# A transformer block with attention and top-2 experts: last attention steps, expert products and final norm rearranged

**Profile.** One profiled execution on the slowest core, in us unless ns is written; L12 is line 12 of the kernel. 1 busy time (PEld: TensorE's weight loads), 2 busy tenths in 40 slices (PEclk: granted clock), 3 DMA queues, 4 the chain that ended last, 5 costly groups with the idle time before them and its releaser, 6 DMA issues.

```text
span 450.4 us, 8220 instructions
## 1 busy us (share of the span) xinstructions
PE 370.5 (82%) x2627; PEld 324.4 (72%) x2628; DVE 348.0 (77%) x1349; ACT 267.7 (59%) x816; POOL 196.8 (44%) x214
## 2 busy tenths in 40 slices
PE   2577999999999999999999999997456668999300
PEld 0566889998998998999899899886345434888200
DVE  3767798899989989989989989976677754565176
ACT  1438878888878887887888898784000103433004
POOL 4037676852553543444445435433130027774500
PEclk9959999999999999999999999999859859999855
DMA  9895000000000000000000000000089306530053
GB/s 184 284 335 97 1 1 1 1 1 2 1 1 2 1 1 1 2 1 1 1 2 1 1 1 2 1 1 2 0 221 318 71 8 52 50 27 17 5 182 93
DMA packets 34298, 22.27 MB, mean 49 GB/s; under 512 B 15528, under 2 KB 31288, under 8 KB 34128
## 3 DMA queue, kind: packets, MB, share of 16 engines
q1 hardware_dynamic: 32016, 19.89, 16.2%
q0 software_dynamic: 1280, 1.67, 4.1%
q10 hardware_dynamic: 960, 0.20, 0.2%
HBM read 17.16 MB, written 5.57 MB: 50 GB/s over the span
## 4 chain that ended last, share of the span: by engine, by line
PE 66%; DVE 21%; DMA 4%; ACT 3%; issue 3%; SPq 1%; POOL 1%; POOLq 0%; ACTq 0%; DVEq 0%
PE banks L730 15%; PE banks L732 14%; PE banks L731 14%; PE banks L771 8%; PE banks L960 5%; PE banks L948 4%; DVE kT L1121 2%; DMA xr<-in_L_attn_x_dram 2%; DVE S L1116 2%; PE banks L892 2%; ACT S L595 1%; DVE pT L1121 1%; ACT kT L636 1%; DMA xe_sb<-h_dram,token_of 1%; PE banks L870 1%
## 5 line engine op out<-in xcount | busy, mean ns | idle before, releaser
L491 POOL TENSOR_TENSOR S<-S,rowinv 128x512 f32<-128x512 f32 x64 | 93.9, 1468 | 128.8 <-DVE rowinv L1143 128.8
L595 ACT ACTIVATE S<-S,rowmin 128x128 f32<-128x128 f32 (+1 forms) x256 | 113.6, 447 | 35.1 <-DVE rowmin L1116 35.1
L1116 DVE CUSTOM_DVE_ANT_0 S<-banks,bias_sb 128x128 f32<-128x128 f32 (+1 forms) x256 | 76.0, 353 | 17.3 <-PE banks L732 17.1
L1121 DVE TENSOR_TENSOR pT<-banks,pT 128x512 fp32r<-128x512 f32 x96 | 65.8, 685 | 6.6 <-ACT pT L608 6.2
L771 PE MATMUL banks<-ident,S 128*128 128x128 f32 x384 | 57.6, 272 | 1.7 <-DVE pT L1121 1.6
L608 ACT ACTIVATE pT<-banks 128x512 fp32r<-128x512 f32 x96 | 56.3, 587 | 3.5 <-PE banks L771 3.5
L595 ACT ACTIVATION_READ_ACCUMULATOR S<-S,rowmin 128x1 f32 x256 | 49.1, 192 | 0.0
L1121 DVE TENSOR_TENSOR kT<-banks,kT 128x512 fp32r<-128x512 f32 x64 | 43.1, 687 | 5.5 <-ACT kT L636 4.6
L636 ACT ACTIVATE kT<-banks 128x512 fp32r<-128x512 f32 x64 | 37.4, 599 | 15.7 <-PE banks L732 13.0
L771 PEld LDWEIGHTS banks<-ident,S 128*128 128x128 f32 x384 | 44.3, 140 | 2.6 <-DVE pT L1121 2.3
L1121 DVE TENSOR_TENSOR u_r<-banks,u_r 128x512 fp32r<-128x512 f32 x64 | 43.5, 680 | 3.1 <-ACT u_r L620 3.0
(11 more groups left out here) (236 smaller groups left out, 869.1 us busy)
## 6 DMA issues: line engine op xcount, KB each, us to landing
mod<-mod_dram SPq DMA_DIRECT2D x1, 2304.0 KB, 10.7
bias_sb<-band_dram SPq DMA_DIRECT2D x1, 2048.0 KB, 9.9
w_sb<-in_L_ffn_W_dram SPq DMA_DIRECT2D x1, 2048.0 KB, 13.5
y_got<-ye_dram SPq DMA_DIRECT2D x4, 512.0 KB, 5.5
ye_dram<-zeros SPq DMA_DIRECT2D x1, 1024.0 KB, 13.1
h_dram<-hn SPq DMA_DIRECT2D x1, 1024.0 KB, 7.2
ye_dram<-hn SPq DMA_DIRECT2D x1, 1024.0 KB, 9.1
out_dram<-out_sb SPq DMA_DIRECT2D x4, 256.0 KB, 2.2
```

The source lines that it names most:

```text
L491: t_(part, part, rowinv[:, r, HG * k:HG * k + HG].unsqueeze(2) .to_broadcast([P, HG, hi - lo]), op=ALU.mult).then_inc(normed, 1)
L595: nc.scalar.activation(part, part, ACT.Exp, scale=-1.0, bias=rowmin[:, r, k:k + 1], accum_out=rowsum[:, r, k:k + 1]).then_inc(expd, 1)
L1116: v.tensor_tensor_reduce(out=dst, in0=src, in1=row, scale=-1.0, scalar=3e38, op0=ALU.add, op1=ALU.min, accum_out=rowmin[:, r, col:col + 1] ...
L1121: return v.tensor_tensor(dst, src, high.bitcast(f32), op=ALU.subtract)
```

**Starting point.**

| what | us |
|---|---|
| median of 3 runs | 451.78 (451.64 to 453.49) |
| the profiled execution, its own time | 452.14 |
| its span in the trace | 450.4 |
| mean granted TensorE clock | 0.926 |
| last attention output product ends | 318.60 |
| pace of three-pass products of 256 columns in the last steps, start to start | 0.11 |
| routing begins (L1244) | 330.24 |
| filling products behind the choice of experts (L879 x30) | 334.04 to 337.42 |
| first transposed expert rows copied out (L1359) | 376.40 |
| last second product of an expert ends | 420.45 |
| first row chunk added (L1411) | 430.33 |
| last vector instruction ends | 447.78 |

**Task.**

```python
h = layernorm(x) * (1 + ca) + sa                     # x: 8 x 256 x 128
x = x + ga * attention(h)                            # 16 heads of 64, causal, relative bias
h = layernorm(x) * (1 + cb) + sb                     # 2048 rows
x = x + gb * ffn(h)

def ffn(x):                                          # 8 experts, top 2, capacity 320
    logits = x @ Wr + br
    top_vals, top_idx = top_k(logits, 2); w = softmax(top_vals)
    ...                                              # each expert keeps its 320 largest gates
    xe = x[tok]
    h1 = gelu(einsum('ech,ehf->ecf', xe, W1) + b1[:, None, :])
    y = einsum('ecf,efh->ech', h1, W2) + b2[:, None, :]
    out = zeros_like(x).at[tok].add(y * gate[..., None]) + x
    return layer_norm(out, gamma, beta)
```

**Patch.**

- Last steps of attention (34 to 36): the output products run first in steps 34 and 35, and wait for each half of `u` alone. The transpose of the last batch's output, its norm and its `h2` are all made in step 36, where they were spread over 37 to 39. The root comes from ScalarE (Sqrt) with one correcting step on DVE, where DVE made it in twelve links.
- Experts: `W1` and the gathered rows are split in high and low parts, and the first product takes three passes. The second product gives the transposed result (`W2` is the stationary side, the tokens move), ScalarE adds `b2` as a bias, and PE transposes it back, two experts later.
- End: five loads of 4, 4, 4, 2 and 2 tiles on two queues instead of four; ScalarE's root; 6 of 16 tiles are centred and scaled ahead and finished on DVE, the other 10 are normalized by ScalarE; the output is made in place.
- Buffers: the raw `W1` lies where the loaded rows will be, and the routing tables lie under `gT`, `y_sb` and `y_base`.

```diff
-    CHUNKS = ((0, 4), (4, 8), (8, 12), (12, 16))
-    ON_ACT = 3
-    OUT_ORDER = (0, 3, 1, 2)
+    CHUNKS = ((8, 10), (0, 4), (4, 8), (12, 16), (10, 12))
+    NORM_ACT, NORM_DVE = (1, 2, 0), (3, 4)
...
+        LAST_T, LAST_U, LAST_O = GROUPS - 1 + LAG_T, GROUPS - 1 + LAG_U, GROUPS - 1 + LAG_O
...
@@ scalar
+                if at == LAST_U:
+                    nc.scalar.activation(root_of_one[:, :], ident[:, 0:1], ACT.Sqrt)
...
+                if at == LAST_O:
+                    act.wait_ge(var_made, 1)
+                    nc.scalar.activation(nw2[:, 2, :], nw2[:, 0, :], ACT.Sqrt).then_inc(root_made, 1)
...
+            def y_part(e):
+                act.wait_ge(y_ready, e + 1)
+                if e >= 4 and e % 2 == 0:
+                    act.wait_ge(rows_ready, e - 2)
+                nc.scalar.activation(yT[:, e // 2 % 2, slots_of(e)], banks[:, 6, 0:CAP], ACT.Identity,
+                                     bias=b2_sb[:, e:e + 1]).then_inc(yT_copied, 1)
...
+            for s in (1, 3):
+                load_rows(act, s)
+            act.wait_ge(fin_var, 1)
+            nc.scalar.activation(nwt[:, 2, :], nwt[:, 0, :], ACT.Sqrt).then_inc(fin_root, 1)
@@ tensor
+                if at in (LAST_T, LAST_U):
+                    outputs()
...
+                if at == LAST_O:
+                    pe.wait_ge(oT_copied, B)
+                    for t in range(TPB):
+                        last = tr(banks[:, ON_LAST, t * P:(t + 1) * P], oT[:, t * P:(t + 1) * P], ident[:, :])
+                    last.then_inc(oN_ready, 1)
...
             def first(e):
-                    mm(banks[:, 2 + f, 0:CAP], w1_sb[:, e, f * P:(f + 1) * P],
-                       xeT[:, e // 2, CAP * (e % 2):CAP * (e % 2 + 1)],
-                       start=True, stop=True).then_inc(f_ready, 1)
+                    mm3(banks[:, 2 + f, 0:CAP], lambda a: w1_r[:, a, e, f * P:(f + 1) * P],
+                        lambda a: xeT[:, a, e // 2, slots_of(e)], True, True).then_inc(f_ready, 1)
             def second(e):
...
-                for k, (tile, first_row, end_row) in enumerate(y_tiles(e)):
-                    lo = tile * P + first_row - CAP * (e % 2)
-                    for f in range(FT):
-                        last = mm(banks[first_row:end_row, 6 + e % 2, k * C:(k + 1) * C],
-                                  gT[:, e % 2, f, lo:lo + end_row - first_row], w2_sb[:, e, f, :],
-                                  start=f == 0, stop=f == FT - 1)
+                for f in range(FT):
+                    pe.wait_ge(gelu_done, FT * e + f + 1)
+                    last = mm(banks[:, 6, 0:CAP], w2_sb[:, e, f, :], gT[:, e % 2, f, :],
+                              start=f == 0, stop=f == FT - 1)
+                last.then_inc(y_ready, 1)
+            def expert_out(e):
+                pe.wait_ge(yT_copied, e + 1)
+                if 1 <= e < E - 1:
+                    pe.wait_ge(y_copied, rows_of(e))
+                for k, t in enumerate(tiles_out(e)):
+                    last = tr(banks[:, rows_bank(e), k * C:(k + 1) * C], yT[:, e // 2 % 2, t * P:(t + 1) * P], ident[:, :])
+                last.then_inc(rows_ready, 1)
+            expert_in(0)
+            for e in range(E):
+                first(e)
+                if e >= 2:
+                    expert_out(e - 2)
+                if e + 1 < E:
+                    expert_in(e + 1)
+                if e >= 1:
+                    second(e - 1)
+            second(E - 1)
+            expert_out(E - 2)
+            expert_out(E - 1)
@@ vector
+                if at == LAST_O:
+                    b, xb = B - 1, xr[:, NT - TPB:, :]
...
+                    v.tensor_scalar(var, mv2[:, :, 1], EPS, None, op0=ALU.add).then_inc(var_made, 1)
+                    for t in range(TPB):
+                        last = v.scalar_tensor_tensor(t_[:, t, :], xr[:, 2 * b + t, :], mv2[:, t, 0:1],
+                                                      mod[:, b, CB, :], op0=ALU.subtract, op1=ALU.mult)
+                    last.then_inc(norm2_made, 1)
+                    h2_copy(b - 1)
+                    dve.wait_ge(root_made, 1)
+                    link(v.reciprocal(z, a))
+                    link(v.tensor_tensor(a, z, z, op=ALU.mult))
+                    link(v.scalar_tensor_tensor(a, a, -0.5, var, op0=ALU.mult, op1=ALU.mult))
+                    link(v.scalar_tensor_tensor(z, a, 1.5, z, op0=ALU.add, op1=ALU.mult))
...
+            for e in range(E):
+                dve.wait_ge(w1_high, e + 1)
+                v.tensor_tensor(w1_r[:, LO, e, :], w1_raw[:, e, :], w1_r[:, HI, e, :].bitcast(f32),
+                                op=ALU.subtract).then_inc(w1_low, 1)
...
+            centre(NORM_DVE[0])
+            merged(len(CHUNKS) - 1)
+            dve.wait_ge(fin_main, len(CHUNKS))
+            var, z, a = nwt[:, 0, :], nwt[:, 1, :], nwt[:, 2, :]
+            v.tensor_scalar(var, mv[:, :, 1], EPS, None, op0=ALU.add).then_inc(fin_var, 1)
+            centre(NORM_DVE[1])
...
+            for s in NORM_DVE:
+                for t in range(*CHUNKS[s]):
+                    last = v.scalar_tensor_tensor(hn[:, t, :], hn[:, t, :], rstd[:, t:t + 1], xr[:, t, :],
+                                                  op0=ALU.mult, op1=ALU.add)
+                last.then_inc(out_made, 1)
```

More of the change, by code:

```diff
@@ L291, in to_output, with tiles_in, tiles_out, rows_of @@
             dve.wait_ge(scaled, count)
-            nc.vector.tensor_tensor(out_sb[:, lo:hi, :], hn[:, lo:hi, :], xr[:, lo:hi, :], op=ALU.add
+            nc.vector.tensor_tensor(hn[:, lo:hi, :], hn[:, lo:hi, :], xr[:, lo:hi, :], op=ALU.add
                                     ).then_inc(out_made, 1)
[L295 to L300, removed]
+        def tiles_in(e):
+            return range(PAIR // 2 + 1) if e % 2 == 0 else range(PAIR // 2 + 1, PAIR)
+        def tiles_out(e):
+            return range(PAIR // 2) if e % 2 == 0 else range(PAIR // 2, PAIR)
+        def rows_of(e):
+            return PAIR * (e // 2) + (PAIR // 2) * (e % 2)
+        def rows_bank(e):
+            return 7 if e < E - 1 else 0
+        def slots_of(e):
+            return slice(CAP * (e % 2), CAP * (e % 2 + 1))
         def flip(ap):
@@ L664, in _, with x_part @@
             nc.scalar.activation(totals[:, 0, :], banks[:, 2, 0:P], ACT.Copy).then_inc(above_copied, 1)
+            act.wait_ge(ld_w1, 16)
             for e in range(E):
+                nc.scalar.activation(w1_r[:, HI, e, :], w1_raw[:, e, :], ACT.Copy).then_inc(w1_high, 1)
+            def x_part(e):
+                act.wait_ge(x_ready, e + 1)
+                here = tiles_in(e)
+                nc.scalar.activation(xeT[:, HI, e // 2, here[0] * P:(here[-1] + 1) * P],
+                                     banks[:, e % 2, 0:len(here) * P], ACT.Copy).then_inc(x_high, 1)
+            def y_part(e):
[4 more added lines that the diff above has]
+                                     bias=b2_sb[:, e:e + 1]).then_inc(yT_copied, 1)
+            act.wait_ge(ld_b2, 16)
+            nc.scalar.activation(root_of_one[:, :], ident[:, 0:1], ACT.Gelu)
+            x_part(0)
+            for e in range(E + 2):
+                if e >= 2:
+                    y_part(e - 2)
+                if e >= E:
+                    continue
                 for f in range(FT):
@@ L672, in _ @@
                                          bias=b1_sb[:, e, f:f + 1]).then_inc(gelu_done, 1)
-            for s, (lo, hi) in enumerate(CHUNKS[:ON_ACT]):
-                act.wait_ge(fin_stats, 1)
-                for t in range(lo, hi):
+                if e + 1 < E:
+                    x_part(e + 1)
+            nc.scalar.activation(root_of_one[:, :], ident[:, 0:1], ACT.Sqrt)
+            act.wait_ge(y_sent, 16 * PAIR * E // 2)
+            for s in (1, 3):
+                load_rows(act, s)
+            act.wait_ge(fin_var, 1)
+            nc.scalar.activation(nwt[:, 2, :], nwt[:, 0, :], ACT.Sqrt).then_inc(fin_root, 1)
+            act.wait_ge(fin_stats, 1)
+            for s in NORM_ACT:
+                for t in range(*CHUNKS[s]):
                     nc.scalar.activation(hn[:, t, :], hn[:, t, :], ACT.Identity, scale=rstd[:, t:t + 1],
@@ L791, in weighted, with outputs @@
                         lambda a: pT1[:, r, a, 2 * k:2 * k + 2, :], False, True).then_inc(u_ready, 1)
+                def outputs():
+                    if not has(at, LAG_O):
+                        return
+                    n, r, g = m - LAG_O, (at - LAG_O) % 2, (at - LAG_O) % NHG
+                    if at == LAG_O:
+                        pe.wait_ge(g_copied, 4)
+                    if g == 0 and w_at(at) >= 2:
+                        pe.wait_ge(oT_copied, w - 1)
+                    for j in range(HG):
+                        if j % 2 == 0:
+                            pe.wait_ge(u_copied, 2 * n + j // 2 + 1)
+                        last = mm3(banks[:, OB, 0:T], lambda a: G_r[:, a, HG * g + j, :], lambda a: u_r[:, a, r, j, :],
```

(129 more changed lines are left out.)

158 lines of the change are left out of this document (70 added, 88 removed).

**Predicted.** It took a DVE chain to bound attention's end, PE the experts, and singly issued stores to limit their gain. 4.7 - 0.8 + 3.0 + 2.3 = 9.2 us, rounded down a little for new waits: 443.0 us, range 439.5 to 447.0.

**Effect.** Faster: a run takes 2.2% less time than it did.

The changed kernel took 442.0 us (median, 441.48 to 443.57), the kernel before 451.71 us in the same runs: a ratio of 0.9777, 95% interval 0.9755 to 0.98, so 9.0 to 11.1 us less. Its profiled execution has a span of 440.6 us, against 450.4 us.

The account below looks back on a forecast made before the run.

Parts of the forecast that it names:

- The chain of the last batch: End of attention: DVE chain begins near 318.7 instead of 321.43 us and takes 4.3 instead of 6.3; 4.7 us won.
- A table reload behind the root: End of attention: reloading ScalarE's exponential table after its root costs 0.8 us, as 3.4 us of filling products leave no slack.
- The experts: Expert products and stores: an expert falls from 5.5 to 4.7 us, but stores issued singly limit the gain to 3.0 us.
- the 5 of the forecast: Experts: the last products would end some 5 us earlier.
- A second product: Experts: 24 instructions taking 2.9 us would cost 2.35 us, plus 0.3 for transposes back.
- a start of the first expert: Experts: a longer start, costing 0.5 us once.
- the start of the five stores: Stores after the last two experts: five, 1.29 us each, could begin near 416 instead of 419.1 us.
- The end: End stage: 1.8 us from DVE waits and passes, 0.5 from a smaller last store and first load; 2.3 us won.
- The last passes: End stage, chain to last output: DVE no longer waits for ScalarE and has fewer passes; 1.8 us won.
- The strongest way to the other side: W1 splitting (5.5 us) and table loads on the path, TensorE's clock low through the experts: 455 us; chance of slower 0.03.

**Why the prediction was right, and where its steps were off.**

The forecast was 443.0 us (439.5 to 447.0); the kernel took 442.0 us, 9.7 less than before. The main cause of the gain, its largest part, is the end of attention: with that part alone in the kernel before, it took 447.34 us against 451.44 (ratio 0.9901, so 4.5 us), and the trace has the routing 4.48 us earlier, counted from the last unchanged work. That is a little under half of the whole gain; the experts give 2.5 us and the end 1.9.

- **The chain of the last batch, forecast 4.7 us, was 4.5.** I had said that it would begin earlier, at the last half of the output products instead of behind a transpose that waited for the batch before, and that it would lose eight small links. It starts 2.53 us earlier and is 1.93 us shorter. With the root given back to DVE in twelve links the routing began 1.58 us later, so the links are shown. With the output products back at their old place the chain began 0.25 us later and the routing no later at all, so the earlier place of the products added nothing. What is left of the earlier start is the regrouping, above all the transposes: in the kernel before they began 1.96 us after the last output was copied out, in the changed one 0.06 us after it. No run puts this wait back alone.
- **A table reload behind the root, forecast at 0.8 us, cost nothing.** This step failed. The load is there and takes 1.28 us, but it is a record of its own ahead of the exponential and does not wait for the exponential's input: it ran from 326.39 to 327.67 us, DVE's choice of experts went on until 328.58, and DVE then waited 0.28 us for the exponential, as in the kernel before. I had looked for slack behind the exponential, in the 3.4 us of filling products, and not ahead of it, where ScalarE idled. The Trainium skill, in "ScalarE: Activation LUTs", section "What ACT_TABLE_LOAD costs", gives about 1283 ns for the load and 1380 ns of drain for every switch of sets. The trace agrees with the first figure, 1.28 us; no run here shows the drain.
- **The experts, forecast 3.0 us, gave 2.5.** The mechanism held: the products end earlier, but five stores issued 1.29 us apart still follow. Counted from the first gather, the last product ended 5.3 us earlier (46.76 us behind it, where it was 52.09), a little more than the 5 of the forecast. A second product took 2.16 us instead of the 2.35 that I had put, which outweighed a start of the first expert 0.72 us later instead of 0.5 (0.27 of it in the arrival of the first rows) and a wait of 0.66 us of the last product for ScalarE's copy of its bank. The term that was too large is the start of the five stores: forecast 3.1 us earlier, it came 2.5 us earlier. The first of them waited 1.76 us for rows of the seventh expert, whose transposes back stand behind the last product in PE's program. From the end of that product to the last store there are 6.6 us, where there were 3.8. No run moves these transposes ahead of it. With the first products alone in the plain type again the kernel took 445.51 us (ratio to the kernel before 0.9849 instead of 0.9777, 3.3 us more), so the three passes carry more than this whole term, and PE sets the pace. The experts' part alone in the kernel before gave no gain that can be told (ratio 0.9987, 0.9962 to 1.0012); its trace has 1.2 us less between the first gather and the last store, with the granted clock at 0.50 in the first expert.
- **The end, forecast 2.3 us, gave 1.9.** The last passes are 1.76 us shorter, as forecast (1.8), and the first load came 0.66 us sooner. But DVE then waited 0.47 and 0.67 us for the second and third load, and from the first addition to the end of the statistics it took 8.04 us, where it took 7.34. I had put no wait there. With the end alone changed the kernel took 449.15 us against 451.44 (ratio 0.9941), and DVE has two such waits, so they come from the new loads. A load on ScalarE's queue took 6.3 us to land, in the kernel before one took 5.5 in the median; that the loads on two queues slow each other down is my reading, and no run separates it from their new sizes and order.
- **A term was missing that belongs to no change.** 0.9 us of the difference of the two spans stood before step 34, the first that was changed, and goes with the granted clock early in the run (0.82 from 30 to 36 us in the kernel before, 0.97 in the changed one); no run tests it. The sum of my terms was 9.2 us, the three parts measured 8.9 by the traces; that the median moved by 9.7 is partly this. So the closeness of the forecast is in part luck: the reload that cost nothing (0.8 us) and this 0.9 us made up for what attention, the experts and the end gave less (0.2, 0.5 and 0.4).
- **The strongest way to the other side did not come in the changed kernel's profile.** It had TensorE's clock at its lower level through the experts, and the splitting of `W1` and table loads on the path. The profile has the granted clock at 1.00 there, and the splitting, 4.91 us, ended at 367.69 us, ahead of the first transposed rows at 370.59. But with the experts' part alone in the kernel before the clock did fall to 0.50 from 380 to 383 us, in the first expert, and seven of ten executions took 2.7 us more than the other three.

**What to carry to other kernels.**

When a drained pipeline ends in a chain for its last item, look first at what that chain waits for only because of program order or a shared buffer: here transposes that waited for another batch's logits to leave their bank cost more (some 1.9 us, read from the trace) than the eight extra links of the root (1.6 us). A function table load can be free if its engine is idle before the input comes, as here; look for slack ahead of the instruction, not behind it. Where products feed stores that are issued one by one, count the stores that remain after the last product, for they keep their full length whatever the products gain, and look at what is ordered behind that product: here the rows of the expert before it.

**What the runs showed of the hardware.**

- **Issue of gathers beside DVE.** In the changed kernel the first three indirect gathers on GpSimd took 1.63, 1.28 and 1.50 us while DVE subtracted one SBUF tile from another (eight operations of 0.6 us from 362.78 on), and 1.00 us once it had stopped. The profiles of the three kernels without this work of DVE have 1.22, 1.00 and 1.00, and those of the five with it 1.62 or 1.63, 1.28 and 1.49 or 1.50. No run takes out this work alone.
- **DVE beside GpSimd.** The same addition to `xr`, both inputs in SBUF, took 0.71 us in the changed kernel, when it began 0.30 us into a GpSimd addition of 0.73 us, and 0.42 us with the output products at their old place, when it began 0.60 us into it. The Trainium skill, in "SBUF — State Buffer", section "Who interferes with whom", says that a DVE instruction with two SBUF inputs contends with a GpSimd instruction that reads SBUF. The trace agrees for the first of these two, which took 0.29 us more; the 0.13 us of overlap in the second cost nothing that shows.
- **TensorE's clock at the start of the experts.** The granted clock rose from 0.50 to 1.00, that is from 1.2 to 2.4 GHz, during the filling products (products without use for the result, behind the routing) ahead of the experts. In two of the profiles (the experts' part alone, and the changed kernel with its first products in the plain type) it fell to 1.2 GHz again in the first expert, after PE had been idle for 0.62 and 1.17 us, or 0.55 and 1.17 us, on the two sides of the first transposes. In the changed kernel it stayed at 2.4 GHz after 1.10 and 1.17 us. What decides it is open: no run here changed the filling alone.
